# A fused token, attention and FFN block: plain ternary weights in the FFN's first product, its low-rank path as a product of its own, and a new order of the work

### Which function is being tuned?

```python
# B=32 samples, S=256+77 tokens, D=256, H=16 heads of 16, HID=1024, RANK=16
h = concat(clip(sum(abs(conv2x2(x)))), txt)             # tokens of the image and of the text
h = h + attn(layernorm(h))                              # softmax(q k' / 4 - slope_h * |i - j|) v, then W_out
def bitlinear(x, w):
    scale = clip(mean(abs(w), axis=1), 1e-5)            # one scale for each output row
    return x @ (clip(round(w / scale), -1, 1) * scale).T
n = layernorm(h)
t = bitlinear(n, w_fc) + gate * (n @ v.T @ fast_b.T @ u.T)   # v: 16x256, fast_b: 16x16, u: 1024x16
h = h + bitlinear(relu(t) ** 2, w_proj)
```

### Which lines change?

The FFN's first weights become the bare ternary values -1, 0 and 1 in one float16 array; the scale of each output row is applied where the ReLU drains the bank. The low-rank path becomes a product of its own: `z` is `n` times the gated `v` and `fast_b`, as four 32-column blocks beside each other in one bank, with high and low float16 parts, and a fifth matmul of each chunk adds `u` (divided by the row scale, also in parts) times `z`. The second product waits for its squares pair by pair. On GpSimd the differences of the image's edges move ahead of the second norm's deviation, and the sum of the edges moves behind the bias addition. The table `ORDER` and the assignment to the two banks are new throughout. The additions of distances stay where they were, on VectorE.

```diff
+Z_UNIT = 64.0
+U_BLOCKS = [0, 0, 0, None, 0, None, 1, None]
...
 ORDER = {
-    0: [0, 1, "empty0", "empty1", 2, "empty2", "xt0", "pv3"],
-    1: [0, 1, "empty1", "empty0", "xt1", "mt1", 2, "*scales1", "empty2", "low_bv"],
-    2: [0, 1, "otok3", "empty0", "empty1", "y2", "ont1", 2, "empty2"],
-    3: [0, 1, "qk0", "empty1", "proj0", "empty0", "*tern0", "*scales2", "qk1", "*tern1", "*split", 2, "*tern2",
-        "*high0", "empty2"],
-    4: [0, "qk2", 1, "low01", "*tern3", "empty1", 2, "empty0", "empty2", "proj1", "qk3", "mt2", "*norm2", "scale2"],
-    5: [0, 1, "empty0", "low23", "empty1", 2, "empty2", "pv0"],
-    6: [0, 1, "empty1", 2, "empty0", "empty2", "v01", "low45", "otok0", "*wo"],
-    7: [0, "*normalize2", 1, "empty1", "empty0", 2, "low67", "empty2", "*split", "x2t0", "x2t1"],
-    8: [0, 1, 2, "*edges", "*proj0", "empty0", "empty2", "*proj1", "empty1", "pv1"],
-    9: [0, 1, "empty1", "*high1", 2, "empty0", "mt3", "ffn0", "ffn1", "empty2", "w2t0", "ffn2", "w1t0"],
-    10: [0, "w1t1", 1, "empty0", 2, "empty1", "v2", "empty2", "w2t1", "ffn3", "otok1"],
-    11: [0, "*square0", 1, "empty0", 2, "empty1", "empty2", "w2t2", "*square2", "*split", "ffn4", "ffn5"],
-    12: [0, "*round2", 1, "empty1", 2, "w2t3", "*square4", "empty0", "ffn6", "empty2", "ffn7", "*square6"],
-    13: [0, 1, 2, "empty0", "w1t2", "empty2", "empty1", "*round6", "pv2", "mt0"],
-    14: [0, 1, "*norm1", "empty0", "empty1", 2, "empty2", "ont0", "y0"],
-    15: [0, 1, 2, "empty1", "w1t3", "otok2", "*normalize1", "empty0", "y1", "empty2", "*split"],
+    0: [0, 1, "empty1", "empty0", 2, "pv3", "empty2", "xt0", "xt1"],
+    1: [0, "*scales1", 1, 2, "*tern0", "empty0", "empty1", "empty2", "otok3", "y2"],
+    2: [0, 1, "empty0", 2, "empty1", "mt1", "qk0", "empty2", "ont1", "*scales2"],
+    3: [0, 1, "*tern1", "empty1", "*split", 2, "empty0", "qk1", "*high0", "empty2", "proj0", "*proj0", "*lowu"],
+    4: [0, 1, "empty0", "empty1", 2, "empty2", "qk2", "proj1", "pv0"],
+    5: [0, "*proj1", 1, "*norm2", "*wo", "empty0", 2, "empty2", "qk3", "empty1", "mt2"],
+    6: [0, "w2t0", "empty0", 1, "*tern2", 2, "empty2", "empty1", "otok0", "v01", "*normalize2"],
+    7: [0, 1, "empty1", "empty0", "x2t0", "x2t1", 2, "*tern3", "empty2", "scale2", "*split"],
+    8: [0, 1, "empty0", "empty1", "ut0", 2, "z", "*edges", "pv1", "mt3", "empty2"],
+    9: [0, 1, "empty0", "w1t0", 2, "*high1", "empty1", "w1t1", "ffn0", "ffn1", "empty2", "v2"],
+    10: [0, 1, "ut1", "*square0", 2, "empty1", "empty0", "empty2", "ffn2", "ffn3"],
+    11: [0, 1, "empty0", "*square2", "w2t1", "empty1", "low_bv", "ffn4", "*split", "ffn5", 2, "w1t2", "empty2",
+        "*round2", "*square4", "otok1"],
+    12: [0, "ffn6", "w2t2", "empty0", 1, 2, "empty2", "ffn7", "empty1", "mt0"],
+    13: [0, 1, "*square6", "empty0", "empty1", 2, "*round6", "empty2", "*norm1", "pv2"],
+    14: [0, 1, "empty0", 2, "empty2", "y0", "empty1", "w2t3", "w1t3", "otok2"],
+    15: [0, 1, "empty1", "empty0", 2, "empty2", "*split", "y1", "ont0", "*normalize1"],
 }
...
-        w1T = pair("w1T", [P, NC, HID], F16)
+        w1T = sb("w1T_ternary", [P, NC, HID], F16)
+        u_rows = sb("u_rows", [P, HID], F16)
+        z_weights = sb("z_weights", [P, NC, 2, 2 * RANK], F16)
+        z_parts = sb("z_parts", [P, S], F16)
...
 # GpSimd
                     pool.tensor_tensor(y_sb[:, :, :], y_sb[:, :, :], h_mid[:, :, :], ALU.add).then_inc(y_summed, 1)
                 if has("next", it):
                     low_part(nxt, 0)
+                if has("load", it):
+                    differences(it + 2)
                 if has("prev", it):
                     make_rstd(1, it - 1)
-                if has("load", it):
-                    differences(it + 2)
-                    sum_edges(it + 2)
                 if has("next", it):
                     if has("own", it):
 
...
                     pool.tensor_tensor(h_bias[:, :, :], h_new[:, :, :],
                                        bias_bc[:, 1:2, :].to_broadcast([P, NT, D]),
                                        ALU.add).then_inc(h_bias_ready, 1)
+                if has("load", it):
+                    sum_edges(it + 2)
+                if has("next", it):
                     low_part(nxt, 1)
                 if has("load", it):
                     image_tokens(it + 2)
...
 # ScalarE
                 if kind == "mt":
                     take_maxima(name, it, n)
                 if kind == "w1t":
-
+                    take(name, it, w1T[:, n // 2, 4 * P * (n % 2):4 * P * (n % 2 + 1)])
+                if kind == "ut":
+                    take(name, it, u_rows[:, 4 * P * n:4 * P * (n + 1)])
+                if kind == "z":
                     take_wait(act, name, it)
-                    act.activation(w1T[0][:, n // 2, 4 * P * (n % 2):4 * P * (n % 2 + 1)], bank[BANK_OF[name]][:, :],
-                                   ACT.Copy, scale=W_UNIT).then_inc(w1T_high, 1)
+                    act.activation(z_parts[:, :], bank[BANK_OF[name]][:, 0:S], ACT.Copy).then_inc(z_high, 1)
                 if kind == "w2t":
                     take(name, it, w2T[:, 2 * n:2 * n + 2, :].rearrange("p m d -> p (m d)"))
                 if kind == "xt":
...
                     if not (isinstance(it, int) and it == 1):
 
                         wait_alone(act, squares_ready, (it - 1) * 4)
-                    take(name, it, relu_T[:, n, :], func=ACT.Relu, scale=1.0 / W_UNIT)
+                    take(name, it, relu_T[:, n, :], func=ACT.Relu, scale=scale1[:, n:n + 1])
 
             def square(it, m):
 
...
 # VectorE
-            def take_low_rank(name, it):
+            def take_z_weights(name, it):
 
                 take_wait(dve, name, it)
-                m = int(name[3])
-                for i in (m, m + 1):
-                    last = dve.scalar_tensor_tensor(
-                        out=w1_nat[:, i, :], in0=w1_nat[:, i, :], scalar=scale1[:, i:i + 1],
-                        in1=bank[BANK_OF[name]][:, (i - m) * D:(i - m + 1) * D], op0=ALU.mult, op1=ALU.add)
-                last.then_inc(drained[BANK_OF[name]], 1)
+                step(dve.tensor_scalar(z_full[:, :, :], bank[BANK_OF[name]][:, 0:NC * RANK].rearrange(
+                    "p (c r) -> p c r", c=NC), gate_bc[:, :], Z_UNIT, ALU.mult, ALU.mult))
+                dve.tensor_copy(z_weights[:, :, 1, 0:RANK], z_full[:, :, :])
+                step(dve.tensor_copy(z_weights[:, :, 0, 0:RANK], z_full[:, :, :]))
+                dve.tensor_tensor(z_weights[:, :, 0, RANK:2 * RANK], z_full[:, :, :], z_weights[:, :, 0, 0:RANK],
+                                  ALU.subtract).then_inc(drained[BANK_OF[name]], 1)
+
+            def u_parts():
+
+                step(dve.reciprocal(inverse1[:, :], scale1[:, :]))
+                step(dve.tensor_scalar(inverse1[:, :], inverse1[:, :], 1.0 / Z_UNIT, None, ALU.mult))
+                step(dve.tensor_tensor(u_nat[:, :, :], u_nat[:, :, :], inverse1[:, :].rearrange(
+                    "p (m r) -> p m r", r=1).to_broadcast([P, NM, RANK]), ALU.mult))
+                for i in (i for i, part in enumerate(U_BLOCKS) if part is None):
+                    dve.memset(u_cols[:, :, i, :], 0.0)
+                for i in (i for i, part in enumerate(U_BLOCKS) if part == 0):
+                    last = dve.tensor_copy(u_cols[:, :, i, :], u_nat[:, :, :])
+                step(last)
+                dve.tensor_tensor(u_cols[:, :, U_BLOCKS.index(1), :], u_nat[:, :, :], u_cols[:, :, 0, :],
+                                  ALU.subtract).then_inc(u_ready, 1)
 
             def take(name, it, fn):
                 take_wait(dve, name, it)
...
                 nxt, prv = it + 1, it - 1
                 kind, n = kind_of(name)
                 if name == "low_bv":
-                    dve.wait_ge(ffn_loaded, 16 * 7)
-                    take(name, it, lambda ps: dve.tensor_scalar(low_bv[:, :], ps[0:RANK, 0:D], gate_bc[0:RANK, :], None,
-                                                                ALU.mult))
-                if kind.startswith("low") and n:
-                    take_low_rank(name, it)
-                if kind == "w1t":
-
-                    dve.wait_ge(w1T_high, n + 1)
-                    where = (slice(None), n // 2, slice(4 * P * (n % 2), 4 * P * (n % 2 + 1)))
-                    take(name, it, lambda ps: dve.scalar_tensor_tensor(
-                        out=w1T[1][where], in0=ps[:, :], scalar=W_UNIT, in1=w1T[0][where], op0=ALU.mult, op1=ALU.subtract))
+                    dve.wait_ge(ffn_loaded, 16 * 6)
+                    take_z_weights(name, it)
+                if kind == "z":
+                    take_wait(dve, name, it)
+                    wait_alone(dve, z_high, it)
+                    dve.tensor_tensor(z_parts[64:96, :], bank[BANK_OF[name]][64:96, 0:S], z_parts[64:96, :],
+                                      ALU.subtract).then_inc(drained[BANK_OF[name]], 1)
                 if name == "scale2":
```

(113 more changed lines are left out.)

### What did one profiled run look like?

How to read it: one execution, slowest core, us unless ns; L and a number is a source line. 1 busy time by engine, 2 the same in 40 slices (tenths; PEclk the granted TensorE clock), 3 DMA queues, 4 the chain that set the end, 5 groups by cost and what they waited for, 6 DMA issues and landing times.

```text
span 1625.5 us, 53262 instructions
## 1 busy us (share of the span) xinstructions
PE 1489.9 (92%) x15622; PEld 983.0 (60%) x15622; DVE 1289.0 (79%) x4841; ACT 1106.2 (68%) x2666; POOL 654.4 (40%) x521
## 2 busy tenths in 40 slices
PE   4779999999999999999999999999999999999985
PEld 2346566666666666666666666566666666666654
DVE  5878888888888888888888888888888888888741
ACT  2357777777777777777777777767767776777652
POOL 3224433444443344454334444433444443444322
PEclk9989999999999999999999999999999999999997
DMA  4112222221222222122222212222221222221100
GB/s 129 57 37 67 75 75 72 65 72 39 72 76 72 73 65 73 42 69 76 72 73 65 73 45 66 75 73 72 65 73 46 65 75 73 73 64 61 56 19 17
DMA packets 120028, 105.79 MB, mean 65 GB/s; under 512 B 30004, under 2 KB 111076, under 8 KB 119992
## 3 DMA queue, kind: packets, MB, share of 16 engines
q1 hardware_dynamic: 119992, 105.33, 21.2%
HBM read 23.14 MB, written 10.91 MB: 21 GB/s over the span
## 4 chain that ended last, share of the span: by engine, by line
PE 49%; DVE 16%; SPq 15%; issue 10%; DMA 3%; POOL 3%; ACT 3%; DVEq 1%; POOLq 0%; ACTq 0%
PE bank L1088 26%; SPq L437 13%; PE slot L1037 8%; PE bank L1061 8%; DVE slot L834 8%; DMA q_aug<-max_rows 3%; POOL act_T_low L528 3%; PE bank L1080 3%; DVE row_max L834 2%; PE bank L1098 2%; DVE act_T_high L971 1%; ACT qk L607 1%; SPq L444 1%; DVE relu_T L935 1%; PE bank L1072 1%
## 5 line engine op out<-in xcount | busy, mean ns | idle before, releaser
L834 DVE CUSTOM_DVE_ANT_0 slot<-slot,dist 128x333 f32<-128x333 f32 (+1 forms) x1536 | 734.0, 531 | 70.2 <-PE slot L1037 54.6
L647 ACT ACTIVATE probsT<-slot 128x333 f32<-128x333 f32 (+1 forms) x1536 | 573.6, 439 | 79.2 <-PE slot L1042 75.2
L1037 PE MATMUL slot<-q_aug,k_aug 62*128 62x333 f16 (+1 forms) x1536 | 245.1, 314 | 32.4 <-DMA q_aug<-max_rows 21.6
L528 POOL TENSOR_TENSOR act_T_low<-relu_T,act_T_high 128x666 fp32r<-128x666 f32 x128 | 204.0, 1605 | 144.6 <-DVE act_T_high L971 84.3
L1037 PE MATMUL slot<-k_aug,q_aug 48*128 48x333 f16 (+1 forms) x1536 | 242.5, 312 | 6.0 <-DVE row_max L834 2.3
L1061 PE MATMUL bank<-probsT,v_sb 128*32 128x333 f32 (+1 forms) x3072 | 243.9, 450 | 2.6 <-DVE x2T_low L827 1.4
L834 DVE DVE_READ_ACCUMULATOR2_ANT row_max<- 128x1 f32 (+1 forms) x1536 | 215.4, 140 | 0.0
L565 POOL TENSOR_TENSOR x<-x,h_mid 128x768 f32<-128x768 f32 x32 | 58.4, 1825 | 385.2 <-DVE x L906 385.2
L1088 PE MATMUL bank<-w2T,act_T_high 128*128 128x256 f32 (+1 forms) x768 | 196.7, 294 | 15.8 <-POOL act_T_low L528 14.8
L1042 PEld LDWEIGHTS slot<-blocks 64*128 64x128 f16 (+1 forms) x3072 | 168.9, 102 | 36.3
L1088 PE MATMUL bank<-w2T,act_T_low 128*128 128x256 f32 (+1 forms) x768 | 188.0, 283 | 0.0
(11 more groups left out here) (133 smaller groups left out, 2818.0 us busy)
## 6 DMA issues: line engine op xcount, KB each, us to landing
v_sb<-v_next SPq DMA_DIRECT2D x32, 768.0 KB, 3.7
q_aug<-qk_parts SPq DMA_DIRECT2D x768, 20.8 KB, 1.9
k_aug<-qk_parts SPq DMA_DIRECT2D x768, 20.8 KB, 1.9
h_old<-h_bias SPq DMA_DIRECT2D x32, 384.0 KB, 2.6
imgA<-x_dram SPq DMA_DIRECT2D x32, 256.0 KB, 2.8
out_dram<-x SPq DMA_DIRECT2D x32, 256.0 KB
imgB<-x_dram SPq DMA_DIRECT2D x32, 128.0 KB, 2.5
q_aug<-max_rows SPq DMA_DIRECT2D x256, 2.6 KB
```

The source lines that it names most:

```text
L528: pool.tensor_tensor(act_T[1][:, m:m + 2, :], relu_T[:, m:m + 2, :], act_T[0][:, m:m + 2, :].bitcast(F32), ALU.subtract).then_inc(squares_ ...
L647: last = act.activation(probsT[0:rows(t), h % RING, t, :], slot[k][0:rows(t), i, 0:S], ACT.Exp, scale=slope(h) / UNIT)
L834: last = dve.tensor_tensor_reduce(slot[k][0:rows(t), i, 0:S], slot[k][0:rows(t), i, 0:S], dist[0:rows(t), (2 - t) * P:(2 - t) * P + S], 1. ...
L1037: last = pe.matmul(slot[k][0:rows(t), a, 0:S], lhs, rhs, start=True, stop=(what == "max"))
```

### How fast was the old version?

| | before |
|---|---|
| time, median of 3 | 1624.01 us (1622.95 to 1630.74) |
| profiled execution: time / span | 1627.31 / 1625.5 us |
| TensorE matmul busy | 1489.9 us (92%), 15622 instructions |
| VectorE busy | 1289.0 us (79%) |
| ScalarE busy | 1106.2 us (68%) |
| GpSimd busy | 654.4 us (40%) |
| chain that ended last | TensorE 49%, VectorE 16%, SyncE's DMA queue 15%, issue 10% |

### Did it help?

Faster: a run takes 1.6% less time than it did.

The changed kernel takes 1600.01 us (median of 4, 1599.14 to 1601.83) against 1625.68 us (the kernel before with one run more than the three of the table before): a ratio of 0.984 with a 95% interval of 0.9813 to 0.9868.

A forecast was written before the change was run, and what follows sets the result against it. The prediction took TensorE, busy 380.6 of 400 us, to bound the kernel. Its terms summed as 1624 - 22 (matmuls) - 8 (waits) - 2 (preparation) + 4 (against) = 1596 us, with 1576 to 1618 us in 8 of 10.

The forecast's parts named there:

- The largest term: First FFN product: 48 matmuls per sample become 40, z comes at 0.45 us; TensorE saves 0.7 us per sample, 22 us.
- on the path that sets the end: Claim that TensorE's 0.7 us per sample, 22 us over 32 samples, comes off the path bounding the kernel's time.
- The 4 us against it: Before ffn0: z's serial drains, mostly hidden, and more than 13.2 us idle from shorter fills; together 4 us lost.
- Against an unchanged drain: First FFN product: each fill gets shorter while its drain stays the same, with two banks, so the 13.2 us idle grows.
- The pairwise waits, 8 us: Second FFN product (y0) waits for each pair of low squares as needed; 8 of 15.8 us idle come back.
- Preparation, 2 us: Preparation loses four low-rank fills and half the transposed weights, gains small steps on u; 2 us saved.
- The strongest way to the other side: Shorter fills wait longer for two banks, new order opens about 1 us waits per sample; about 1630 us, no separate chance.

### Why the time fell, and why the prediction held

The prediction was 1596 us with 1576 to 1618; the time is 1600.01 us, so direction and size were right. The reasons were not, and the number came out right by luck: the new waits brought 17 us where 8 were counted, and all the rest of the change brought 8 us on top of them where 20 were counted.

In what follows, "low squares" are the low part of the squared activations that GpSimd makes, "pairwise waits" are the second FFN product's waits for them one pair at a time, and the period is the time from one sample to the next in the middle of the loop.

**The main cause.** Most of the gain comes from the second FFN product waiting for GpSimd's low squares pair by pair instead of for all four before its first matmul, and without that there is no gain. The kernel before with nothing but the pairwise waits took 1607.9 us, 17.2 of the 25.7 us gained. The changed kernel with the old wait put back took 1626.1 us, a ratio of 1.001 (0.9999 to 1.002) to the kernel before, against 1600.0 us with the pairwise waits: 26.1 us. The two numbers differ because the new order puts that product nearer to the squares: with the old wait, 31.8 us of idle stand before it there, and 14.8 us in the kernel before. Formulation, order and preparation are worth 7.9 us once the pairwise waits are there, and nothing without them. From the end of the first sample to the end of the last, where the varying start is left out, the pairwise waits are worth 12.8 us in the old kernel and 30.8 us in the changed one.

**The largest term, 22 us for the 8 matmuls per sample that TensorE no longer does: wrong.** Its arithmetic held: the FFN's matmuls with z went from 7.11 to 6.47 us per sample on TensorE, 0.64 us less where 0.7 was counted, with z at 0.28 instead of 0.45 us. The step that failed is "on the path that sets the end": every microsecond of it was counted in full, with no price on the other engines.

- The formulation alone in the old order took 1674.8 us, 3.0% more than before. VectorE stood in front of z's subtraction for 1.3 us per sample, and TensorE then waited 10.4 us in 400 us for score slots that VectorE had not emptied; the kernel before has no such wait in that stretch.
- With the pairwise waits and GpSimd's new order added it took 1663.2 us, and with VectorE taking z behind two emptyings of score slots instead of ahead of them 1634.6 us, a period of 47.79 instead of 48.71 us.
- In the new order, with the old wait, it took 1626.1 us. That is as long as before, but by two differences that cancel: a period 0.21 us longer (47.55 against 47.34 us), 6.6 us over the loop, and an earlier start, with the first score product at 39.0 instead of 48.7 us.
- With one matmul more per chunk in the changed kernel, 1.13 us per sample of TensorE's work, the period grew by 0.68 us: its time counts there, but not in full.

**The 4 us against it: half right.** The prediction had z's two drains mostly hidden behind other products in the new order, and they are: neither engine stands idle before z's drains in 400 us of the loop after. It had the idle before the first product grow; it fell from 13.2 to 4.5 us. In the old order it does grow, from 2.1 to 5.2 us in 400 us of TensorE waiting for VectorE's part of these drains, so the mechanism is real and the new order hides it.

**"Against an unchanged drain": wrong.** The scale per row made the ReLU drains 539 ns instead of 450 ns on ScalarE and 563 instead of 504 ns on VectorE. With a constant scale in their place the changed kernel's period was 0.22 us shorter. "Formulation" therefore carries three prices that reading TensorE's rows alone does not show: longer drains, a copy and a subtraction for z (0.45 and 0.51 us), and a chain through three engines. The Trainium skill (ScalarE: Activation LUTs, "What ACT_TABLE_LOAD costs") says that each `[128,1]` pointer operand of an ACTIVATE adds about 93 ns; by that rule the trace agrees, with 89 ns.

**The pairwise waits, 8 us: mis-sized.** They were worth 17.2 us in the old order and 26.1 us in the new one. The prediction took half of the 15.8 us of idle before that product and gave no reason for the half. But that product's first part runs 16 matmuls of 0.12 us, and the last pair is needed only after twelve of them, 1.5 us later, where the whole wait was about 0.4 us; so all of it went.

**Preparation, 2 us: too small.** Without the low-rank fills the kernel before was 4.1 us faster (0.9962 to 0.9987), with the first score product at 43.3 us instead of 47.4 to 48.7 us: each of the four fills held TensorE for 2.05 us ahead of the loop. The new table starts the score products another 5 us earlier, at 38.8 to 39.0 us. In the changed kernel the first sample was done 10.3 us earlier, of which up to 5 us can be the start's own variation.

**The strongest way to the other side**, waits in the banks and the new order that give back what was saved, to about 1630 us, is close to what happened to the formulation and the order: 1626.1 us with the old wait. It didn't end there only because of the pairwise waits. What the new order, or GpSimd's new order, would bring without the formulation was not tried, so the 7.9 us are not divided between them.

### What carries over to other kernels?

A wait for a whole array before a long accumulation is worth splitting, and all of its idle may be counted where the last part is needed later than the wait is long: one line of waits here, at 15 us of idle in 1625, brought twice what a new formulation and a new order added to it. Price such a wait in the new order too: an order that brings work nearer to its inputs makes it longer. When work is taken off the busiest engine, list what the replacement asks of the others (drains, small copies, a chain from engine to engine) and where in their order it stands: one table entry was worth 28.6 us. Don't take two equal times for two equal kernels: compare the period and the start one by one, since they can move against each other. And when a change has several parts, a forecast that comes out right says little about its terms; take the parts out one by one.

### What did the runs show of the hardware?

- A scale read per partition instead of a constant costs 89 ns on a ScalarE activation of 128x333 out of PSUM (450 to 539 ns) and 59 ns on VectorE's two-step drain (504 to 563 ns, with the two operations also in the other order).
- Eight matmuls of 32 columns in two groups of four took 0.28 us together, 0.14 us per group: a group beside each other cost what one float16 matmul of 333 rows costs. The two groups start at 739.26 and 739.42 us here, the next product at 739.54. The Trainium skill (TensorE: Matmul & The Clock Gate, "Wait — 56ns, not 53.3ns?") gives a start-to-start time of N / 2.4 GHz and about 2.5 ns for one; by that an estimate for 333 rows is 141 ns, and the trace agrees with 0.14 us.

```profile
739.26 0.30 PE L1227 MATMUL bank<-x2T_high,z_weights 128*32 128x333 f16 x1
...
739.42 0.30 PE L1227 MATMUL bank<-x2T_low,z_weights 128*32 128x333 f16 x1
...
739.54 1.87 PE L1085 MATMUL bank<-probsT,v_sb 128*32 128x333 f32 x24
```

- The start is not the same in every execution of one program. Between 50 and 100 us the mean granted clock was 0.96 before and 0.80 after, with TensorE busy 37.3 and 38.7 of 50 us; but in the kernel before with only the waits changed, the same program up to there, it was 0.64, with 0.50 (1.2 instead of 2.4 GHz) from 50 to 75 us. So the difference between before and after is not shown to be the change's. The lower clock there did not make the start later: that run reached its first FFN matmul at 137.2 us, the kernel before at 142.0 us. From 200 to 1400 us the clock was 1.00 in all three. No run here isolates what the low stretches cost.
- Waits can hide in a busy TensorE. A matmul of 333 rows is shown at 0.30 us where the next one starts 0.14 us later, so a wait of up to 0.16 us behind it leaves no idle: with 1.13 us of matmuls per sample added, the period grew by 0.68 us and the idle shown stayed at 1.7 us per sample.
